# A test-time memory loop: weight updates by one addition, momentum kept decayed, and a reordered front

## What was changed

In the steps:
- Second weights (C2) are written by one addition of a prepared sum Q and PSUM, as before; now the first weights (C1) are too. Momentum no longer enters as its own addition.
- The momentum E_ is made from PSUM and a copy Bn that is already decayed, in four operations of VectorE that stand between others of the next step; ScalarE decays E_ into Bn, and GpSimd makes Q from the decayed weights Pf and E_ (both column halves).
- The learning rate is multiplied into dz instead of into the token copies. The key and the negative value are added to h1 and to the prediction in PSUM by small matmuls against the identity.
- The transposes into token form go to three places (banks 7 and 6, then 3, and bank 2 for dh1), in place of bank 3 alone. dh1 in token form is a transpose, in place of sixteen matmuls. ktok is transposed in each step, in place of the front.

In the front: ScalarE's first wait is for one small clear; the clears come after the first norm; the gates are columns of the q, k, v product and are summed by one matmul; squares and key transposes go by halves; the copies of gram stand in step 0; counts of filler matmuls differ.

```diff
-AFTER = (8, 14, 10, 4, 0, 20, 4, 39, 6)
+AFTER = (8, 14, 12, 14, 2, 20, 4, 39, 6)
+GAP = (0, 0)
 # GpSimd
+            nc.gpsimd.memset(warm[:, :], 0.0).then_inc(sem("warm"), 1)
             nc.gpsimd.memset(idle[:, :], 0.0)
             nc.gpsimd.memset(xnT[:, :], 0.0).then_inc(sem("idle"), 1)
+            pool.wait_ge(sem("ln"), 1)
...
-            nc.gpsimd.memset(warm[:, :], 0.0).then_inc(sem("cleared"), 1)
...
-            for t in range(T):
-                pool.wait_ge(sem("p2_new"), t + 1)
-                decay(Pf, P, 1, C2, t).then_inc(sem("decay2"), 1)
-                pool.wait_ge(sem("p1_new"), t + 1)
-                decay(Pf, P, 1, C1, t).then_inc(sem("pf1"), 1)
-                pool.wait_ge(sem("m2_new"), t + 1)
-                decay(Me, M, 0, C2, t).then_inc(sem("decay2"), 1)
-                pool.wait_ge(sem("decay2"), 2 * t + 2)
-                nc.gpsimd.tensor_tensor(Q[:, :, C2], Pf[:, :, C2], Me[:, :, C2], ALU.add).then_inc(sem("Q2"), 1)
+            for t in range(1, T):
+                pool.wait_ge(sem("p2_new"), t)
+                decayed(Pf, P, t, C2).then_inc(sem("Pf"), 1)
+                pool.wait_ge(sem("p1_new"), t)
+                decayed(Pf, P, t, C1).then_inc(sem("Pf"), 1)
+                pool.wait_ge(sem("E_new"), B * t)
+                pool.wait_ge(sem("Pf"), 2 * t)
+                nc.gpsimd.tensor_tensor(Q[:, :, C2], Pf[:, :, C2], E_[:, :, C2], ALU.add).then_inc(sem("Q2"), 1)
+                nc.gpsimd.tensor_tensor(Q[:, :, C1], Pf[:, :, C1], E_[:, :, C1], ALU.add).then_inc(sem("Q1"), 1)
 # TensorE, in a step
+                for k, r in enumerate((HI, LO)):
+                    nc.tensor.matmul(bk[r, 2, pair(k)], ident[r, r], kk[r, t, 2 * k:2 * k + 2, 0:C], start=True, stop=False, skip_group_check=True)
...
-                for k, tile in enumerate((g0T, h1z, r0T, g1T)):
-                    ins = nc.tensor.transpose(bk[:, 3, k * DE:(k + 1) * DE], tile[:, :, :].rearrange("p b c -> p (b c)"), ident[:, :])
-                ins.then_inc(sem("toks_ps"), 1)
+                for k, tile in enumerate((g0T, h1z)):
+                    nc.tensor.transpose(bk[:, 7, 256 + k * DE:256 + (k + 1) * DE], tile[:, :, :].rearrange("p b c -> p (b c)"), ident[:, :])
+                for k, r in enumerate((HI, LO)):
+                    nc.tensor.matmul(bk[r, 2, pair(k)], ident[r, r], vn[r, t, 2 * k:2 * k + 2, :], start=False, stop=False, skip_group_check=True)
...
+                for k, tile in enumerate((g1T, dz)):
+                    ins = nc.tensor.transpose(bk[:, 6, 256 + k * DE:256 + (k + 1) * DE],
+                                              tile[:, :, :].rearrange("p b c -> p (b c)"), ident[:, :])
+                ins.then_inc(sem("toks_ps"), 1)
...
-                for b in range(B):
-                    r = slice(32 * b, 32 * b + C)
-                    nc.tensor.matmul(bk[r, 3, 128:128 + D], da1T[:, b, 0:C], w1T[:, b, HROW[b]], start=True, stop=False, skip_group_check=True)
-                for b in range(B):
-                    r = slice(32 * b, 32 * b + C)
-                    nc.tensor.matmul(bk[r, 3, 128:128 + D], dz[:, b, 0:C], fold[:, :], start=False, stop=True, skip_group_check=True)
-                nc.tensor.transpose(bk[:, 3, 256:384], da1T[:, :, :].rearrange("p b c -> p (b c)"), ident[:, :]).then_inc(sem("d1tok_ps"), 1)
+                nc.tensor.transpose(bk[:, 3, 192:256], kk[LO, t, :, :].rearrange("p b c -> p (b c)"), ident[LO, LO])
+                pe.wait_ge(sem("r0T"), n)
+                for k, tile in enumerate((r0T, da1T)):
+                    ins = nc.tensor.transpose(bk[:, 3, 256 + k * DE:256 + (k + 1) * DE], tile[:, :, :].rearrange("p b c -> p (b c)"), ident[:, :])
+                ins.then_inc(sem("late_ps"), 1)
 # ScalarE
-            act.wait_ge(sem("cleared"), 1)
+            act.wait_ge(sem("warm"), 1)
...
+            def carried(t, bs):
+
+                for b in bs:
+                    nc.scalar.activation(Bn[:, b, :], E_[:, b, :], ACT.Copy, scale=gates[:, 0, b, t + 1:t + 2]).then_inc(sem("Bn"), 1)
 # VectorE
+            def first_weights(t):
+
+                dve.wait_ge(sem("Q1"), t)
+                nc.vector.tensor_tensor(P[:, :, C1], Q[:, :, C1], bk[:, 4:8, C1], ALU.add).then_inc(sem("p1_new"), 1)
+
+            def momentum(t, b):
+
+                nc.vector.scalar_tensor_tensor(E_[:, b, :], bk[:, 4 + b, 0:2 * DE], gates[:, 0, b, t:t + 1], Bn[:, b, :], ALU.mult,
+                                               ALU.add).then_inc(sem("E_new"), 1)
...
-                    nc.vector.tensor_tensor(P[:, :, C1], Pf[:, :, C1], M[:, :, C1], ALU.add).then_inc(sem("p1_new"), 1)
-                nc.vector.tensor_tensor(hv[:, :, :], h1_ps, kv[:, t, :, :], ALU.add).then_inc(sem("hv"), 1)
-                if t:
-                    nc.vector.tensor_tensor(M[:, :, C2], Me[:, :, C2], bk[:, 4:8, C2], ALU.add).then_inc(sem("m2_new"), 1)
+                    first_weights(t)
+                    if t > 1:
+                        dve.wait_ge(sem("Bn"), B * (t - 1))
+                    for b in (3, 2):
+                        momentum(t, b)
...
                 nc.vector.tensor_tensor(P[:, :, C2], Q[:, :, C2], bk[:, 4:8, C2], ALU.add).then_inc(sem("p2_new"), 1)
-                for b in range(B):
-                    nc.vector.scalar_tensor_tensor(M[:, b, C1], M[:, b, C1], gates[:, 0, b, t:t + 1], bk[:, 4 + b, C1], ALU.mult,
-                                                   ALU.add).then_inc(sem("m1_new"), 1)
```

More of the change, by code:

```diff
@@ L123, in build @@
         hT = sb("hT", [128, E, HC, NTOK // 2])
[L124 to L126 removed]
+        kf, vn, gram = (hT[:, n, :, :].rearrange("p a c -> p (a c)") for n in range(3))
+        kf, vn = (v.rearrange("p (t b c) -> p t b c", t=T, b=B) for v in (kf, vn))
+        gram = gram.rearrange("p (t d) -> p t d", t=T)
         qq = sb("qq", [128, NTOK])
@@ L140, in build @@
         w2T = sb("w2T", [128, B, DE])
-        w1T = sb("w1T", [128, B, DE])
+        w1T = sb("w1T", [128, B, D])
         g0T, r0T, g1T, da1T, h1z, dz, dh1z = (sb(n, [128, B, 32]) for n in ("g0T", "r0T", "g1T", "da1T", "h1z", "dz", "dh1z"))
[L143 to L147, removed]
+        toks = sb("toks", [128, 2, 2 * DE])
+        g1tok, dtok, g0tok, h1tok = (toks[:, n // 2, n % 2 * DE:(n % 2 + 1) * DE] for n in range(4))
+        late = sb("late", [128, D + 2 * DE])
+        ktok, r0tok, da1tok = late[:, 0:D], late[:, D:D + DE], late[:, D + DE:]
+        dh1tok = sb("dh1tok", [128, DE])
         da0tok = sb("da0tok", [128, DE])
-        hv = sb("hv", [128, B, C])
         q0, u0, t0, s0, q1, u1, t1g, s1, x1 = (sb(n, [128, B, C]) for n in ("q0", "u0", "t0", "s0", "q1", "u1", "t1g", "s1", "x1"))
@@ L245, in _ @@
             nc.gpsimd.memset(kk[:, :, :, C:], 0.0)
-            for t in (kz, kv):
-                nc.gpsimd.memset(t[:, :, :, :], 0.0)
-            nc.gpsimd.memset(M[:, :, :], 0.0)
+            nc.gpsimd.memset(Bn[:, :, :], 0.0).then_inc(sem("pads"), 1)
             nc.gpsimd.memset(sc0[:, :, :], 0.0)
@@ L255, in _, with decayed @@
                 nc.gpsimd.memset(t[:, :, :], 0.0)
-            nc.gpsimd.memset(qq[:, :], 0.0)
-            nc.gpsimd.memset(warm[:, :], 0.0).then_inc(sem("cleared"), 1)
-            pool.wait_ge(sem("cleared"), 1)
+            nc.gpsimd.memset(qq[:, :], 0.0).then_inc(sem("cleared"), 1)
+            def decayed(dst, src, t, cols):
+                return nc.gpsimd.tensor_tensor(dst[:, :, cols], src[:, :, cols], wide(gates[:, 1, :, t], DE), ALU.mult)
+            C1, C2 = slice(0, DE), slice(DE, 2 * DE)
@@ L260, in _ @@
+            pool.wait_ge(sem("gates"), 1)
             pool.wait_ge(sem("kk_a"), 1)
-            nc.gpsimd.tensor_copy(kz[HI, :, 0:2, :], kk[HI, :, 0:2, 0:C]).then_inc(sem("kz"), 1)
             pool.wait_ge(sem("kk_v"), 1)
[L263 to L268, removed]
@@ L306, in busy, with gap @@
                     nc.tensor.matmul(bk[:, bank, 0:512], idle[:, 0:128], idle[:, 128:128 + 512], start=True, stop=True)
+            def gap(place, bank, first):
+                for _ in range(GAP[place]):
+                    nc.tensor.matmul(bk[:, bank, first:512], idle[:, 0:128], idle[:, 128:128 + 512 - first], start=True, stop=True)
             pe.wait_ge(sem("idle"), 1)
@@ L316, in _ @@
                     ins.then_inc(sem("xnT_ps"), 1)
-            pe.wait_ge(sem("ld_a"), 32)
-            pe.wait_ge(sem("xnT"), 2)
+            busy(AFTER[4], 7)
+            pe.wait_ge(sem("ld_a"), 16)
             for n in range(NT):
-                ins = nc.tensor.matmul(bk[:, 4 + n // 2, (n % 2) * 192:(n % 2 + 1) * 192],
+                if n % 4 == 0:
+                    pe.wait_ge(sem("xnT"), n // 4 + 1)
+                ins = nc.tensor.matmul(bk[:, 4 + n // 2, (n % 2) * 256:(n % 2) * 256 + QKV],
                                        xnT[:, n * 128:(n + 1) * 128], wqkv[:, :], start=True, stop=True)
@@ L323, in _ @@
                     ins.then_inc(sem("qkv_ps"), 1)
-            for n in range(2):
```

(171 more changed lines are left out.)

149 lines of the change are left out of this document (61 added, 88 removed).

## What the kernel has to compute

```python
B, T, C, D, DE = (4, 16, 16, 64, 128)
def _mlp(params, h):
    for w1, w2 in params:
        h = h + jax.nn.gelu(h @ w1) @ w2
    return h
def assoc_loss(p, k, v):
    return jnp.mean((_mlp(p, k) - v) ** 2)
def step(carry, x_t):
    params, mom = carry
    k = _l2norm(x_t @ Wk)
    v = x_t @ Wv
    lr = MAX_LR * mean(sigmoid(x_t @ w_lr), axis=1)
    forget = mean(sigmoid(x_t @ w_forget), axis=1)
    eta = mean(sigmoid(x_t @ w_eta), axis=1)
    g = grad_fn(params, k, v)               # of assoc_loss, per sample
    new_mom = eta * mom - lr * g
    new_params = params * (1 - forget) + new_mom
# x + _mlp(mean of the last params over samples, q), q = _l2norm(x @ Wq)
```

## The kernel as it stood

| | before |
|---|---|
| time, median of three | 684.01 us |
| profiled execution | 682.48 us |
| its span on the core | 680.4 us |
| TensorE busy | 633.3 us (93%), 7489 matmuls |
| VectorE busy | 303.0 us (45%) |
| ScalarE busy | 221.1 us (32%) |
| GpSimd busy | 89.4 us (13%) |
| mean granted TensorE clock | 0.826 |

### Its profile

One profiled execution on the slowest core, in us unless ns is written; L12 is line 12 of the kernel. 1 busy time (PEld: TensorE's weight loads), 2 busy tenths in 40 slices (PEclk: granted clock), 3 DMA queues, 4 the chain that ended last, 5 costly groups with the idle time before them and its releaser, 6 DMA issues.

```text
span 680.4 us, 18044 instructions
## 1 busy us (share of the span) xinstructions
PE 633.3 (93%) x7489; PEld 385.4 (57%) x7489; DVE 303.0 (45%) x1325; ACT 221.1 (32%) x1076; POOL 89.4 (13%) x101
## 2 busy tenths in 40 slices
PE   5779999999999977998999999999999999999997
PEld 3556666666666635323865555555555555555554
DVE  3754344344344336757034444444444444444443
ACT  1323323323323324650003333333333333333332
POOL 5324234234234401000000000000000000000000
PEclk8755555555555578899999999999999999999999
DMA  7200000000000000000000000000000000000000
GB/s 232 102 2 2 2 2 2 2 1 2 2 2 1 2 1 1 0 1 0 1 1 1 1 3 2 2 1 2 2 2 2 2 2 3 1 2 2 2 1 18
DMA packets 3016, 7.07 MB, mean 10 GB/s; under 512 B 1649, under 2 KB 2166, under 8 KB 2806
## 3 DMA queue, kind: packets, MB, share of 16 engines
q1 hardware_dynamic: 2934, 5.92, 2.5%
HBM read 5.66 MB, written 0.26 MB: 9 GB/s over the span
## 4 chain that ended last, share of the span: by engine, by line
PE 79%; DVE 15%; ACT 3%; POOL 1%; issue 1%; DVEq 0%; ACTq 0%; POOLq 0%
PE bk L678 30%; PE bk L654 13%; PE bk L610 4%; PE bk L306 3%; PE bk L407 3%; PE bk L648 3%; DVE mem L1002 2%; PE bk L538 2%; PE bk L354 2%; PE bk L556 2%; DVE mem L1000 2%; PE bk L441 1%; DVE mem L972 1%; PE bk L449 1%; PE bk L417 1%; PE bk L452 1%
## 5 line engine op out<-in xcount | busy, mean ns | idle before, releaser
L678 PE MATMUL bk<-idle 128*64 128x512 bf16 (+1 forms) x930 | 226.2, 362 | 0.0
L654 PEld LDWEIGHTS bk<-mem,lvh 64*64 64x64 f32 x3072 | 79.6, 132 | 85.9 <-DVE mem L1152 85.8
L678 PEld LDWEIGHTS bk<-idle 128*64 128x64 bf16 x930 | 81.2, 109 | 51.2
L654 PE MATMUL bk<-mem,lvh 64*64 64x4 f32 x3072 | 102.0, 203 | 0.1
L1149 DVE TENSOR_TENSOR_SCAN bk<-gx 128x16 f32<-128x16 f32 x256 | 51.2, 200 | 113.8 <-ACT gx L833 113.8
L833 ACT ACTIVATE gx<-bk 128x8 f32<-128x8 f32 x256 | 47.1, 184 | 157.5 <-PE bk L654 157.5
L272 POOL TENSOR_TENSOR mem<-mem,gates 128x512 f32<-128x512 f32 x48 | 49.6, 1047 | 129.5 <-DVE mem L1000 111.7
L1152 DVE SCALAR_TENSOR_TENSOR mem<-og,bk 128x4 f32<-128x4 f32 x256 | 40.7, 159 | 57.5 <-ACT bk L837 57.5
L837 ACT ACTIVATE bk<-bk 128x4 f32<-128x4 f32 x256 | 40.4, 158 | 49.8 <-DVE bk L1149 49.8
L1155 DVE SCALAR_TENSOR_TENSOR gx<-mem,bk 128x4 f32<-128x4 f32 x255 | 41.4, 162 | 8.9
L835 ACT ACTIVATE og<-bk 128x4 f32<-128x4 f32 x256 | 44.4, 173 | 0.0
(11 more groups left out here) (292 smaller groups left out, 800.4 us busy)
## 6 DMA issues: line engine op xcount, KB each, us to landing
cw<-in_cw SPq DMA_DIRECT2D x1, 3456.0 KB, 10.9
w<-in_w SPq DMA_DIRECT2D x2, 512.0 KB, 3.5
xs<-in_x SPq DMA_DIRECT2D x1, 256.0 KB, 2.8
memw<-in_memw SPq DMA_DIRECT2D x1, 256.0 KB, 2.7
out<-xs SPq DMA_DIRECT2D x1, 256.0 KB, 2.1
lu<-in_lu SPq DMA_DIRECT2D x1, 97.5 KB
wqkv<-in_wqkv SPq DMA_DIRECT2D x1, 96.0 KB, 2.6
lv<-in_lv SPq DMA_DIRECT2D x1, 96.0 KB
```

Of the source, the lines that this page charges most:

```text
L654: return nc.tensor.matmul(bk[HALF[n], 3 * (s // CH % 2) + g, c:c + B], lvh[HALF[k], g, :], hist[HALF[k], s, :], start=False, stop=True, sk ...
L678: nc.tensor.matmul(bk[0:D, 7, 0:n], idle[:, 0:D], idle[:, 128:128 + n], start=True, stop=True)
```

## Expected

The prediction took each step as close to a TensorE chain at a granted clock of 0.50, broken by waits for VectorE. Savings of 14 (steps), 8 (front) and 1 us (after) sum to 23, so 661 us, 8 in 10 between 644 and 672.

## On the chip

The edit saved 3.0% of the run time.

The changed kernel takes 663.72 us, the median of four runs (662.38 to 667.29), against 684.71 us before (684.0 to 685.64, with one run more than in the table above). The ratio is 0.9701, with a 95% interval from 0.9657 to 0.9745: 21.0 us saved, where 23 were forecast.

What follows compares the result with a forecast made beforehand.

Steps and rivals of the forecast that it cites:

- 8 in the front: Ahead of the steps: about 3 us from ScalarE's square root no longer waiting for GpSimd's clearing, about 5 from other changes.
- 1 behind the steps: After the last step: the momentum additions go there too, saving 1 us.
- The term for a step: Memory steps: 11.85 us a step expected where it took 12.75, 0.9 less, so 14 us over 16 steps.
- TensorE's added work: Each step: one more full transpose, a transpose of k and small products adding k and -v, about 0.4 us.
- The momentum in gaps: Steps: momentum moves to VectorE and ScalarE in gaps, and most of it should hide behind matmuls.
- The strongest way to a slower end: Steps: four wider momentum operations, 0.7 us each, stand on the chain; 13.75 us a step, 691 us; slower 0.06.
- ScalarE's earlier square root: Front: the square root no longer waits for GpSimd's clearing, mean subtraction then bounds, about 3 us come back.
- the rest: Front: splitting the squares, dropping the learning-rate copies and doing work in step 0 give about 5 us more.
- the steps lifting it: Steps: denser work could lift the clock above 0.50, TensorE's work shrinking toward half, time toward 600 us; one in ten.

## Review

### Why the prediction came out right, and where its sum was wrong

The forecast was 661 us and the kernel took 663.72. The total was right by two errors that cancel, which was luck: 14 us were expected in the 16 steps, 8 in the front and 1 behind the steps. The 15 steps behind step 0 gave 3.1 us. What lies ahead of the end of step 0 (the VectorE addition that writes its second weights) gave 14.6 us in the trace of the changed kernel, its longest execution, and 18.2 in that of a kernel whose momentum works on 32 of 256 columns and whose front differs by one clear. The stretch behind the steps gave nothing; it took 2.8 and 0.6 us more.

**The main cause.** The kernel is faster because the memory loop starts earlier. The product a1T of step 0 on TensorE starts at 39.09 us before the change and at 24.86 after (24.79 in the other trace): 14.2 us of the 21.0 saved. Of these, 7.5 us are gained up to the normalized keys, which VectorE starts to write at 22.41 us before and at 14.87 after, by a shorter wait and a higher clock; the part on the front below tells of them. The other 6.7 are gained between the finished keys and a1T, by a shorter list of VectorE: this stretch took 15.39 us and takes 8.70. Before the change VectorE was busy for 13.9 of its first 14.8 us, and the chain of waits ran through it alone.

That the list held the loop is shown for one part of it. With only the four learning-rate copies put back on VectorE, 3.99 us of work, a1T started 1.5 us later (26.36 us), and the kernel took 668.37 us, 4.7 more than the changed one. It is 1.5 and not 3.99 because after the change TensorE's own work fills that stretch: the first derivative term of step 0 on VectorE (21.11 us, and 38.46 before) came 9.8 us nearer to the keys, but TensorE is not ready for what follows it until 23.81 us. Why the medians differ by more than 1.5 us is open; the clock of step 0 is the likely reason. The rest of the list (the differences k - v, the clears of PSUM, the gate sums, the scaled copies of gram and k) was read from the traces and not undone by itself.

**The term for a step was mis-sized: TensorE's added work.** The step was read rightly as a TensorE chain at a granted clock of 0.50 with waits for VectorE. The waits went nearly as forecast: 15.2 us over 15 steps became 3.4. But the sum had TensorE's work at 11.74 - 0.56 + 0.4 = 11.6 us a step, and it was 12.30. With the 0.56 us that were taken away, the additions cost 0.56 + 0.56 = 1.12 us, almost three times the 0.4 that was allowed for them. The estimate took the price of one transpose within a group of four (1.11 us for four, 0.28 each); alone between other products the transpose of dh1 costs 0.41 us on the chain, that of k, half as wide, 0.30, and the four small products that add -v cost 0.36. The trace before had the price of a lone transpose: that of da1T took 0.41 us on the chain there too. With the transpose of k and the products with -v left out, the step took 11.87 us in place of 12.53 and the kernel 652.32 us: TensorE's work is the step, one to one.

**The momentum in gaps was free, as forecast.** The strongest way to a slower end was that the four wider momentum operations would stand on the chain (691 us). With these operations on 32 columns in place of 256 they took half the time on VectorE (243 ns in place of 477), and the step stayed at 12.53 us, the kernel at 663.43. They lie wholly behind TensorE.

**The front was undersized, by its clock and by VectorE's list.** The forecast gave about 3 us to ScalarE's earlier square root and 5 to the rest. The list is told above. Of the 7.5 us up to the keys, 4.05 are the earlier start: the first transposes begin at 7.57 us in place of 11.62. With the wait for GpSimd's clears put back they began at 9.82, yet the kernel took 664.97 us, only 1.3 more, which the intervals don't tell from nothing. Another 2.5 us are the granted clock, which the forecast left out. Before the change it was 0.50 from 11 to 17 us, and the transposes of x took 1.90 us and the q, k, v product 4.44; after it, at 1.00, they took 1.03 and 2.78. With the old counts of fillers (matmuls whose result nobody reads) in the front the kernel took 668.70 us, 5.0 more. The clock then fell at 18 to 19 us and was still 0.50 in step 0. In three of the five traces with the new counts it fell at 18 us too, but was back at 1.00 at 22 us. These 5 us and the parts above are not to be added up as if they were apart, because the clock decides how long the work between them takes.

**The clock in the steps stayed low.** One in ten was given to the steps lifting it. TensorE is busy in 12.30 of 12.53 us there, and the granted clock is 0.50 in the steps. Where an execution came through step 0 at 1.00 (three of the traces), it fell back to 0.50 within the first two us of the next step.

**Behind the steps nothing was gained.** One us was expected, since the four momentum additions are gone from there. The first matmul behind the loop starts 4.5 us after the start of the last second-weights addition, and it was 4.1 before. One VectorE addition grew to 1.93 us there; the last section tells of it.

### What to carry to other kernels

When an engine is near fully busy at a stage, a change that trades another engine's wait for that engine's own work gains only the difference: price the added instructions as single ones between others, not at their price within a run of like ones. Before sizing a loop, size what stands in front of it: here it gave 14 us and more, and fifteen steps gave 3.1. Read a gain at an operation that the chain still passes through after the change: the first derivative term of step 0 came 9.8 us nearer to the keys, the product behind it only 6.7. And where a clock rises and falls, a filler's value is read from the work behind it; nearly the same front, in two traces, had its step 0 last 10.7 and 6.8 us from the same point on.

### What the runs showed of the hardware

**A small VectorE operation can last as long as its GpSimd neighbour.** Behind the steps the changed kernel runs two additions of the same size, 128 x 128, one after the other. Its timeline there (start us, us, engine, line, operation, tiles):

```profile
222.56 1.89 POOL L291 TENSOR_TENSOR w1g<-w,lng 128x1024 f32<-128x1024 f32 x1
222.67 1.93 DVE L1035 TENSOR_TENSOR FS<-mem 128x128 f32<-128x128 f32 x1
224.53 0.28 DVE L1036 TENSOR_TENSOR FS<-mem 128x128 f32<-128x128 f32 x1
```

The first starts 0.11 us after GpSimd's operation and ends 0.15 us after it, and the second takes 0.28 us. Before the change GpSimd had nothing there at that moment, and the first took 0.28 us too. With the learning-rate copies put back on VectorE one of them shows the same: 32 x 16 numbers took 1.78 us, to 21.67 us, beside a GpSimd operation of 1.91 us that ended at 21.65. The Trainium skill says on the page "SBUF — State Buffer", section "Who interferes with whom", that a VectorE instruction with two SBUF inputs contends with a GpSimd instruction that reads SBUF. The addition agrees with it. The Trainium skill says there too that a copy can contend when it enters a mode that uses two ports, and that whoever issues first then has the shared ports for the whole instruction. The copy's time agrees with it; which mode it ran in no run here shows.

**The same front at two clocks.** In the changed kernel's profiled execution the granted clock fell between 23 and 24 us, and step 0 ran at 0.50; from its transposes of the second weights (23.81 us) to the second-weights addition (34.55) it took 10.7 us. In an execution of the kernel whose momentum works on 32 of 256 columns, with one more clear on GpSimd in the front, the clock was 0.50 from 18 to 21 us and 1.00 from 22 to 31, and the same part of step 0 (24.21 to 31.00) took 6.8 us. The 3.9 us between them would be most of the spread of the changed kernel's four runs (662.38 to 667.29), but only the longest of these was traced. Why the clock falls in the one place or the other was not settled; the profiled execution had a gap of 1.58 us on TensorE at 22.04 us, the other one of 0.51 at 23.52.
